# Moving two PSUM copies of an attention loop to ScalarE, and its division to the output stage

### What is the reference?

```python
q, k = _apply_rope(q, cos, sin), _apply_rope(k, cos, sin)
att = jnp.einsum('bqhd,bkhd->bhqk', q, k) / jnp.sqrt(HD)      # s = 4096, H = 16, HD = 16
att = jax.nn.softmax(att, axis=-1)
y = jnp.einsum('bhqk,bkhd->bqhd', att, v).reshape(b, s, H * HD)
return y @ w_o.T
```

### Which lines change?

The copy of the sums and the copy of the closing product go from VectorE to ScalarE, put into its sequence of exponentials behind tile 3 and tile 14 of the next unit. The small copy writes `m.y` directly, which now keeps the 17th column. The reciprocal and the product with it leave the loop: in the output stage VectorE inverts all sums of weights, a chunk at a time, and the GpSimd copy becomes a product with the inverse. TensorE's code is as it was.

```diff
-    m.y = sb("y", [P, UNITS, QT, HD])
+    m.y = sb("y", [P, UNITS, QT, HD + 1])
...
+            def copy_sums(u):
+                a.wait_ge(s_weighted, GROUPS * (u + 1))
+                a.wait_ge(s_turned, u + 1)
+                a.copy(sums[:], ps_sum[:]).then_inc(s_sums, 1)
+
+            def copy_total(u, slot):
+                a.wait_ge(s_turned, u + 2)
+                a.copy(m.y[:, u, :, :].rearrange("p i d -> p (i d)"),
+                       ps_max[:, slot, 0:QT * (HD + 1)]).then_inc(s_total, 1)
...
                     a.activation(probs[:, t % 8, :], ps_exp[:, EXP_BANK[t % 4], :], ACT.Exp, scale=0.25).then_inc(s_exp, 1)
+                    if t == 3 and not first:
+                        copy_sums(u - 1)
+                    if t == 14 and not first:
+                        copy_total(u - 1, sum_slot(r))
...
-            def copy_sums(u):
-                v.wait_ge(s_weighted, GROUPS * (u + 1))
-                v.wait_ge(s_turned, u + 1)
-                v.tensor_copy(sums[:], ps_sum[:]).then_inc(s_sums, 1)
-
-            def add_groups(u, slot):
-                v.wait_ge(s_turned, u + 2)
-                wait(v, s_y, u)
-                v.tensor_copy(total[:].rearrange("p i d -> p (i d)"),
-                              ps_max[:, slot, 0:QT * (HD + 1)]).then_inc(s_total, 1)
-
-            def invert(u):
...
-                v.reciprocal(inv[:], total[:, :, HD]).then_inc(s_inv, 1)
-
-            def divide(u):
...
-                v.tensor_tensor(m.y[:, u, :, :], total[:, :, 0:HD],
-                                inv[:].unsqueeze(2).to_broadcast([P, QT, HD]), ALU.mult).then_inc(s_y, 1)
...
-                    g.tensor_copy(tile[:, i, :, :], y[:, :, c, i, :]).then_inc(s_tile, 1)
+                    if i == 0:
+                        g.wait_ge(s_inv, c + 1)
+                    g.tensor_tensor(tile[:, i, :, :], y[:, :, c, i, 0:HD],
+                                    inv[:, c, i, :].unsqueeze(2).to_broadcast([P, HEADS, HD]),
+                                    ALU.mult).then_inc(s_tile, 1)
...
+            for c in range(NQB):
+                v.reciprocal(inv[:, c, :, :].rearrange("p i h -> p h i"), y[:, :, c, :, HD]).then_inc(s_inv, 1)
```

More of the change, by code:

```diff
@@ L724, in attend @@
         sums = sb("sums", [P, QB])
-        total = sb("total", [P, QT, HD + 1])
         pick = sb("pick", [P, HD + 1])
-        inv = sb("inv", [P, QT])
         warm = sb("warm", [P, 1])
@@ L741, in attend @@
         s_weighted = sem("weighted")
-        s_total, s_inv = sem("total"), sem("inv")
-        s_sums, s_turned, s_y = sem("sums"), sem("turned"), sem("y")
+        s_total, s_sums, s_turned = sem("total"), sem("sums"), sem("turned")
         s_vh = sem("vh")
@@ L757, in attend @@
         TURN = 4
-        COPY = PAIRS - 3
         def max_slot(u, pair, slot):
@@ L983, in _, with unit @@
             a.activation(warm[:], m.ident[:, 0:1], ACT.Exp).then_inc(s_exp, 2)
-            def unit(u):
+            def copy_sums(u):
[6 more added lines that the diff above has]
+                       ps_max[:, slot, 0:QT * (HD + 1)]).then_inc(s_total, 1)
+            def unit(u, r, first=False):
                 for t in range(KT):
@@ L991, in unit @@
                     a.activation(probs[:, t % 8, :], ps_exp[:, EXP_BANK[t % 4], :], ACT.Exp, scale=0.25).then_inc(s_exp, 1)
-            unit(0)
-            with a.Fori(1, UNITS) as u:
-                unit(u)
+                    if t == 3 and not first:
+                        copy_sums(u - 1)
+                    if t == 14 and not first:
+                        copy_total(u - 1, sum_slot(r))
+            unit(0, 0, first=True)
+            unit(1, 1)
+            with a.Fori(1, UNITS // 2) as pair:
+                for r in range(2):
+                    unit(2 * pair + r, r)
+            copy_sums(UNITS - 1)
+            copy_total(UNITS - 1, sum_slot(0))
         @block.vector
         def _(v):
-            v.memset(inv[:], 0.0).then_inc(s_total, 2)
+            v.memset(neg[:], 0.0).then_inc(s_total, 2)
             v.tensor_reduce(pick[:], m.ident[:].rearrange("p (g d) -> p d g", d=STRIP)[:, 0:HD + 1, :],
@@ L1009, in transposed_shift @@
                 v.transpose(shift_t[:, slot, :], shift[:]).then_inc(s_shift, 1)
-            def copy_sums(u):
-                v.wait_ge(s_weighted, GROUPS * (u + 1))
-                v.wait_ge(s_turned, u + 1)
-                v.tensor_copy(sums[:], ps_sum[:]).then_inc(s_sums, 1)
-            def add_groups(u, slot):
-                v.wait_ge(s_turned, u + 2)
-                wait(v, s_y, u)
-                v.tensor_copy(total[:].rearrange("p i d -> p (i d)"),
-                              ps_max[:, slot, 0:QT * (HD + 1)]).then_inc(s_total, 1)
-            def invert(u):
-                v.wait_ge(s_total, u + 3)
-                v.reciprocal(inv[:], total[:, :, HD]).then_inc(s_inv, 1)
-            def divide(u):
-                v.wait_ge(s_inv, u + 1)
-                v.tensor_tensor(m.y[:, u, :, :], total[:, :, 0:HD],
-                                inv[:].unsqueeze(2).to_broadcast([P, QT, HD]), ALU.mult).then_inc(s_y, 1)
             def negate(u, slot):
@@ L1037, in negate, with maximum @@
                 v.tensor_reduce(shift[:, 0:QT], maxes[:, slot, :, :], AX.X, ALU.max, negate=True).then_inc(s_neg, 1)
-            def maximum(u, slot, pair, done=None):
+            def maximum(u, slot, pair):
                 more = not isinstance(u, int) or u > 0
@@ L1050, in maximum @@
                         transposed_shift(u - 1, 1 - slot, pair + slot - 1)
[L1051 to L1059, removed]
             maximum(0, 0, 0)
@@ L1063, in _ @@
             maximum(2, 0, 1)
-            maximum(3, 1, 1, 0)
+            maximum(3, 1, 1)
             with v.Fori(2, UNITS // 2) as pair:
                 for r in range(2):
-                    maximum(2 * pair + r, r, pair, 2 * pair + r - 3)
+                    maximum(2 * pair + r, r, pair)
             negate(UNITS - 1, 1)
             transposed_shift(UNITS - 1, 1, UNITS // 2 - 1)
[L1070 to L1075, removed]
 def add_attention(nc, m):
@@ L1088, in add_attention @@
         tile = sb("tile", [P, QT, HEADS, HD])
+        inv = sb("inv", [P, NQB, QT, HEADS])
         turned = sb("turned", [P, QT, KE * P])
@@ L1091, in add_attention @@
         ps_o = ctx.enter_context(nc.psum_tensor("wo_ps_o", [P, QT, 512], F32))
-        s_tile, s_turn, s_copy, s_out, s_add = (sem(n) for n in ("tile", "turn", "copy", "out", "add"))
+        s_inv, s_tile, s_turn, s_copy, s_out, s_add = (
+            sem(n) for n in ("inv", "tile", "turn", "copy", "out", "add"))
         block = ctx.enter_context(nc.Block())
```

### Where does the old version spend its time?

One profiled execution on the slowest core, in us unless ns is written; L12 is line 12 of the kernel. 1 busy time (PEld: TensorE's weight loads), 2 busy tenths in 40 slices (PEclk: granted clock), 3 DMA queues, 4 the chain that ended last, 5 costly groups with the idle time before them and its releaser, 6 DMA issues. The chain is left out here.

```text
span 3672.4 us, 127510 instructions
## 1 busy us (share of the span) xinstructions
PE 3521.8 (96%) x48066; PEld 1568.3 (43%) x48066; DVE 3202.0 (87%) x4457; ACT 2427.8 (66%) x4597; POOL 464.8 (13%) x508
## 2 busy tenths in 40 slices
PE   4999979999999999999999999999999999997999
PEld 3665513333333333333333333333333333335666
DVE  7997669998999899989998998999899999984887
ACT  1222537887888788877887887788787888783222
POOL 5554610000000000000000000000000000002554
PEclk9999969999999999999999999999999999999999
DMA  2000220000000000000000010000000000000000
GB/s 87 0 0 0 103 59 12 19 9 20 9 20 11 19 9 19 10 19 11 19 10 19 10 20 10 18 11 17 19 11 20 9 19 11 11 7 1 13 16 17
DMA packets 62663, 66.50 MB, mean 18 GB/s; under 512 B 13264, under 2 KB 60112, under 8 KB 60880
## 3 DMA queue, kind: packets, MB, share of 16 engines
q1 hardware_dynamic: 62416, 62.82, 6.6%
HBM read 45.74 MB, written 16.78 MB: 17 GB/s over the span
## 5 line engine op out<-in xcount | busy, mean ns | idle before, releaser
L1045 DVE TENSOR_REDUCE at_maxes<-at_ps_max 128x1 f32<-128x1024 f32 x2048 | 2410.3, 1218 | 260.8 <-PE at_ps_max L864 244.2
L991 ACT ACTIVATE at_probs<-at_ps_exp 128x512 f32<-128x512 f32 x4096 | 2222.9, 595 | 625.0 <-PE at_ps_exp L875 526.8
L875 PE MATMUL at_ps_exp<-at_q_exp,keys 98*32 98x512 bf16 x16384 | 1251.0, 381 | 29.7 <-issue 22.5
L864 PE MATMUL at_ps_max<-keys,at_q_max 96*32 96x512 bf16 x16384 | 1124.1, 385 | 30.4 <-DMA at_q_max<-q_parts 19.1
L887 PE MATMUL at_ps_sum<-at_probs,vh 128*32 128x512 f32 x8192 | 1061.9, 594 | 1.0 <-ACT at_probs L991 1.0
L875 PEld LDWEIGHTS at_ps_exp<-at_q_exp,keys 98*32 98x32 bf16 x16384 | 424.6, 96 | 845.6 <-ACT at_probs L991 572.2
L864 PEld LDWEIGHTS at_ps_max<-keys,at_q_max 96*32 96x32 bf16 x16384 | 353.7, 96 | 645.4 <-DVE at_maxes L1045 378.8
L830 POOL TENSOR_TENSOR at_shift<-at_neg,at_shift 128x4 bf16<-128x4 f32 x128 | 25.4, 199 | 2778.2 <-DVE at_shift L1037 2778.2
L887 PEld LDWEIGHTS at_ps_sum<-at_probs,vh 128*32 128x32 f32 x8192 | 246.9, 109 | 211.2 <-ACT at_probs L991 69.7
L400 PE MATMUL ffn_ps_gu<-w_gu,ffn_x_turned 128*128 128x352 f32 x1024 | 334.3, 470 | 2.8 <-ACT ffn_x_turned L457 2.8
L467 ACT COPY ffn_h_turned<-ffn_ps_h 128x512 f32<-128x512 f32 x64 | 37.5, 585 | 362.0 <-PE ffn_ps_h L420 362.0
(11 more groups left out here) (105 smaller groups left out, 1562.1 us busy)
## 6 DMA issues: line engine op xcount, KB each, us to landing
keys<-k_parts SPq DMA_DIRECT2D x96, 128.0 KB, 4.4
at_q_exp<-at_shift_t SPq DMA_DIRECT2D x512, 0.5 KB
q_parts<-pj_parts SPq DMA_DIRECT2D x16, 384.0 KB, 2.6
k_parts<-pj_parts SPq DMA_DIRECT2D x16, 384.0 KB, 2.6
at_q_max<-q_parts SPq DMA_DIRECT2D x128, 48.0 KB
at_q_exp<-q_parts SPq DMA_DIRECT2D x128, 48.0 KB
x<-in_x SPq DMA_DIRECT2D x4, 1024.0 KB, 11.6
at_q_max<-q_parts SPq DMA_DIRECT2D x128, 32.0 KB
```

The source lines that it names most:

```text
L864: mm = pe.matmul(ps_max[r:r + STRIP, max_slot(u, pair, slot), (n % 2) * 512:(n % 2 + 1) * 512], q_max[0:ROWS, slot, i * P + r:i * P + r + ...
L875: mm = pe.matmul(ps_exp[r:r + STRIP, EXP_BANK[t % 4], :], keys[0:ROWS + SHIFT, key_slot, t * P + r:t * P + r + STRIP], q_exp[0:ROWS + SHIF ...
L991: a.activation(probs[:, t % 8, :], ps_exp[:, EXP_BANK[t % 4], :], ACT.Exp, scale=0.25).then_inc(s_exp, 1)
L1045: v.tensor_reduce(maxes[:, slot, n // 4, n % 4:n % 4 + 1], ps_max[:, max_slot(u, n, slot), :], AX.X, ALU.max).then_inc(s_reduced, 1)
```

### What were the times without the change?

| what | value |
| --- | --- |
| time, median of 3 runs (lowest, highest) | 3675.12 us (3674.5, 3683.85) |
| the profiled execution: its time, its span | 3674.21 us, 3672.4 us |
| busy over the span: TensorE, VectorE, ScalarE, GpSimd | 96%, 87%, 66%, 13% |
| 128 x 1024 maximum on VectorE, 2048 of them | 1218 ns each |
| 128 x 512 exponential on ScalarE, 4096 of them | 595 ns each |
| copy of the sums on VectorE, 128 of them | 681 ns each |
| copy of 128 x 256 from PSUM on ScalarE (another stage) | 372 ns |
| GpSimd copy of the output stage, 32 of them | 400 ns each |
| one chunk of the output stage (transposes at 3337.36, 3341.83, 3346.31) | 4.47 us |

### Faster or slower?

Change in run time: +1.1%.

The changed kernel takes 3721.37 us (median of 4 runs, 3711.84 to 3721.56) against 3677.57 us before: a ratio of 1.0111, 95% interval 1.0089 to 1.0132, so about 1.1% or 44 us slower. The profiled execution took 3721.56 us, with a span of 3719.8 us.

The account below looks back on a forecast made before the run. Three engines were taken as almost level, with TensorE and ScalarE in a ring. Per unit 0.7 - 0.45, some 0.2 us, gave 25 us over 128 units; with 6 us for the output stage, 3705 us, range 3655 to 3735.

Parts of the forecast that it names:

- its ring with ScalarE: Attention loop: weighted sums wait for their group's last exponential, next exponentials for TensorE; added copies sit here, 0.7 us per unit.
- VectorE's relief: Attention loop: VectorE sheds copies, reciprocal and product; at most 0.45 us per unit recovered where a copy holds up a maximum.
- delay the second half of the scores: Attention loop: the small copy follows an exponential, so these scores start near 2009.75 instead of 2009.45, 0.3 us later.
- The handoff: Attention loop: from a ScalarE copy's end to what waits for it, estimated at half of a 0.41 us gap.
- delay the first weighted sums: Start of a unit: these wait for the large copy after the fourth exponential, starting near 2023.92, 0.4 us later.
- a forecast of 0.2 us a unit and 25 us: Attention loop: net loss after recovery, some 0.2 us per unit, 25 us over 128 units.
- The forecast's own sum: Attention loop: 0.7 us added per unit minus 0.45 us recovered, stated as some 0.2 us net.
- The output stage was to lose 6 us: Output stage: GpSimd copy of 0.40 us becomes a 1.28 us product, four per chunk, 5.1 against 4.47 us; adds 6 us.
- The rival forecast: Attention loop: freed VectorE removes stalls in every group; unit about 21.6 us, kernel about 3630 us; faster had chance 0.18.

### Why was the prediction right, and where its terms were off?

The main cause of the loss is the place of a 0.21 us copy. In the changed kernel ScalarE copies the closing product only after the exponential of tile 14, and TensorE's second pair of scores behind that product waits for the copy. With the copy one exponential earlier, in a gap where ScalarE was idle, and nothing else changed, the kernel took 3691.28 us instead of 3721.37, and the loop got back 25.4 of the 38.1 us that it had lost. One exponential later it took 3777.97 us. The rest of the loop's loss, 12.7 us, is near the 10.9 us that the large copy cost when it alone was moved.

- The forecast was slower, 3705 us within 3655 to 3735; measured were 3721.37. Direction and mechanism held: the copies were put where TensorE waits for them, in its ring with ScalarE (the weighted sums wait for exponentials, and the next exponentials for TensorE's tiles), and VectorE's relief did not make up for it.
- The small copy was said to delay the second half of the scores by 0.3 us a unit. That stretch of scores grew from 1.05 to 1.27 us, so the delay is 0.22 us. The handoff, from the copy's end to the start of what waits for it, had been put at half of 0.41 us and was shorter: the weights of the waiting scores load 0.05 us after the copy ends (2011.04 to 2011.09).
- The large copy was said to delay the first weighted sums by 0.4 us a unit and VectorE's relief to give back up to 0.45 us, so together nothing. Moved alone it made a unit 0.08 us longer (21.65 to 21.73 us) and the kernel 3689.78 us against 3675.57. This is the term of the sum that was mis-sized, on both sides: in the mean of 118 steady units the stretch into the first weighted sums grew by 0.27 us (2.70 to 2.97), and the relief was 0.21 us in the next stretch (2.81 to 2.60) and 0.05 us at the closing product, with 0.07 us more lost in the stretch between, which the forecast had not in it. The forecast had the weighted sums start 0.79 us after the fourth exponential (a copy of 0.585 us and a handoff of about 0.2). In one unit of the changed kernel it was 0.62 us, as the copy began 0.12 us before that exponential ended and the handoff took 0.15 us (2025.30 to 2025.45); in the mean it is 0.58 us. The relief of 0.45 us had counted two groups of 3.0 and 2.85 us against 2.6; the two stretches around the copy took 2.70 and 2.81 us in the mean.
- In all, a forecast of 0.2 us a unit and 25 us became 0.30 us and 38 us in the loop. The forecast's own sum, 0.7 - 0.45, is 0.25 us, which is 32 us over 128 units.
- The output stage was to lose 6 us, since a GpSimd product was priced at 1.28 us after another one of the same shape, with two full operands. With one operand broadcast it took 627 ns, four of them fit into the 4.47 us of a chunk, and the chunk did not grow. The loop's miss of 13 us and this one of 6 us partly offset each other, which is luck.
- The rival forecast, that a freer VectorE shortens every group, is refuted: with only the reciprocal and the product taken out of the loop, about 0.38 us of VectorE's work per unit, a unit stayed at 21.66 us and the kernel took 3678.2 us against 3675.57. VectorE only waited longer for scores, 235.0 us instead of 208.9 between 700 and 3180 us.
- Not all of the 44 us comes from the change. The spans of the two profiled executions differ by 47.4 us: 38.1 us lie in the loop, 4.8 us ahead of its first copy of the sums, 4.0 us in the feed-forward layer at the end, and 0.4 us between the loop and that layer. The feed-forward layer's code is unchanged, and its time does not go with the change: it took 298.6 us before and 302.6 us after, but 302.7 us with the large copy alone moved and 297.0 us with the small copy one exponential later, at mean granted clocks of 0.97, 0.96, 0.96 and 0.98 of full speed. The first copy of the sums began at 549.1 us before and at 553.9 us after, but at 547.5 us with the small copy one exponential earlier, in a kernel that otherwise is the changed one. So 38 us are what the change cost, and 31 us had been forecast.

The Trainium skill, "PSUM — Partial Sum Buffer", section "Engine vs sequencer instructions", says that the queues of ScalarE, VectorE and GpSimd are strictly first in, first out. For ScalarE the trace agrees: in the changed kernel a closing product ended at 2010.04, ahead of exponential 14, which started at 2010.34; its copy still stood behind that exponential, at 2010.83, and the second pair of TensorE's scores, at 2011.09, behind both.

The Trainium skill, "Perfetto Trace Analysis", section "Identifying the Most-Contended Engine", advises to improve the engine with the highest occupancy first, but to judge TensorE by its share of peak arithmetic and by the busy time of its weight loads instead of its matmuls. Weight loads are busy for 43% of the span here, so VectorE with 87% would come first, and taking work from it gave nothing (3678.2 us against 3675.57): in this loop the order of the waits decides and not the share.

### What carries over to other kernels?

Where engines run in a ring, price a moved instruction by who waits for it and by what stands ahead of it in its new engine's order, not by its length: here a copy of 0.21 us cost 0.22 us a unit behind one exponential and 0.71 us behind two, each against its place ahead of both, where it cost nothing that shows (a unit of 21.73 us, as with the small copy on VectorE and the large one alone moved). Read the rows of several units before sizing a term: the forecast was read from a unit with 0.41 us ahead of its weighted sums, where five of eight units have 0.26 us. Put such a copy where the new engine is idle just as the data are ready; the idle time in the rows shows the place. Work taken from an engine that stands idle ahead of its instructions is worth only as much as others wait for it; a run with that part alone shows how much.

### What did the runs show that was not expected?

- Every second head, when TensorE's loop over two heads goes round, one unit takes 26.6 to 29.2 us instead of 21.65, six times in the kernel before, 33 us in all; the changed kernel has the same six, also 33 us. The trace puts 22.5 us of TensorE's idle time there down to no other engine ("issue", 6 times, up to 5.2 us). With each of these stops goes a fall of the granted clock. At the first, TensorE stood idle for 5.24 us, the granted clock was 0.50 of full speed (1.2 GHz) from 878.3 to 884.9 us, and eight shifted products took 1.04 us there and 0.60 us when the clock was back:

```profile
879.93 1.04 PE L875 MATMUL at_ps_exp<-at_q_exp,keys 98*32 98x512 bf16 x8 [5.24 <-issue]
...
884.94 0.60 PE L875 MATMUL at_ps_exp<-at_q_exp,keys 98*32 98x512 bf16 x8
```

So about 10 of the 33 us are left for the slower clock, an estimate from 33 - 22.5. The granted clock of 1.00 for the whole stretch is a mean that hides these drops, and the mean of 21.95 us that was taken for a unit before the change holds these turns; a steady unit took 21.65. What stops TensorE there wasn't tried.

- A GpSimd product of 128 x 256 with a broadcast operand took 627 ns, where a difference of two full operands of the same size took 1278 ns in another stage. Whether the broadcast or the stage makes the difference wasn't tried.
- The large copy and the small one cost 0.08 and 0.12 us a unit alone, but 0.30 us together. With one of them moved, 0.05 us came back at the other's place (at the closing product 3.08 to 3.02 us, ahead of the first weighted sums 2.70 to 2.65); with both moved, neither did. The reason is not shown.
